# Expert input rows in a routed ViT layer: rows gathered by each turn, or scattered by the tokens into one DRAM region per expert

### What does this kernel compute?

```python
h = tokenise(x)                                     # patches @ W + b, class token, positions
h = layernorm(h + attention(h))                     # h1: causal, rotary, one head
logits = h @ gate
weights, selected = top_k(logits, 2); weights = softmax(weights)
g, u = einsum(h, w1), einsum(h, w3)                 # every expert
eo = einsum(silu(g) * u, w2)
out = layernorm(h + sum over experts of eo * weight) # only the two selected count
```

### What was edited?

A DRAM tensor `x_rows` of 8 regions of 624 rows, and 12 spare rows, takes the place of `h1_rows`. A row has 258 floats: the h1 row, its home row, and its row in `late_rows`. Two DMAs first fill all 4992 region rows with blanks (zeros, and a slot number as the home row). Once the places are known, VectorE works out for each token the two rows it belongs to, and GpSimd issues 12 indirect scatters of up to 112 rows, six for each half of the groups, from `h1_x` and from a copy of it with the second choice's home rows (`h1_x2`). The scatters wait for all eight filling DMAs, blanks and home rows. A turn then loads its rows with one plain DMA into one of three buffers. `slot_tokens`, the gathers, `select` for turns 0 to 6 and the index sums are gone. The transposes for turn 1 now stand behind the down products of turn 0; those of later turns stay ahead of the down products.

```diff
-ZERO_DMAS = 7
+ZERO_DMAS = 6
+HOME_COL, LATE_COL, XW = D, D + 1, D + 2
+REGION = PASSES * SLOTS
+X_ROWS = E * REGION
...
-            sp.wait_ge(s_setup, 3)
-            sp.dma_start(h1_dram[0:SLOTS, :].rearrange("(p r) d -> p r d", r=ST), y_sb[:, 0]).then_inc(s_zeros, 16)
+            sp.wait_ge(s_blank, 2)
+            for t in range(ST):
+                sp.dma_start(x_dram[0:X_ROWS, :].rearrange("(r t p) c -> t p r c", t=ST, p=SLOT_T)[t],
+                             blank[:, t].unsqueeze(1).broadcast_to([SLOT_T, E * PASSES, XW])).then_inc(s_zeros, 16)
+            sp.wait_ge(s_setup, 4)
             for rows, n in ((y_home, 4), (y_late, 2)):
                 for r in range(n):
                     sp.dma_start(rows[SLOTS + r * ZERO_ROWS:SLOTS + (r + 1) * ZERO_ROWS, :].rearrange("(p r) d -> p r d", r=2 * ST),
                                  y_sb[0:ZERO_P].rearrange("p a t d -> p (a t) d")).then_inc(s_zeros, 16)
-            for g in range(NG):
-                finished(sp, g, s_h1, s_h1_late)
-                for p0, p1 in parts(g):
-                    sp.dma_start(h1_dram[SLOTS + g * GT + p0:SLOTS + g * GT + p1, :], h1[p0:p1, g, :]).then_inc(s_h1_dram, 16)
...
+            def load_x(p, e):
+
+                h, w = HALF_W[p], WIDTH[p]
+                sp.dma_start(xg[0:h, p % 3], x_parts[bass.ds(e, 1), 0:w, :].rearrange("o (t p) c -> p (o t) c", p=h)).then_inc(s_xg[p], 16)
             e1 = expert_at(1)
             load_w13(e1, 1)
             load_w2(e1, 1)
+            sp.wait_ge(s_x_rows, 16 * 2 * NG)
+            load_x(1, e1)
+            load_x(0, 0)
             for p in range(E):
                 par = p % 2
                 if p + 2 < E:
                     e = expert_at(p + 2)
                     sp.wait_ge(s_gu_mm, MT * p + MT)
                     load_w13(e, par)
+                    if p > 0:
+                        sp.wait_ge(s_y_dram[(p - 1) % 2], 16 * ST * ((p + 1) // 2))
+                    load_x(p + 2, e)
                     sp.wait_ge(s_y_mm, p + 1)
                     load_w2(e, par)
...
+            def again(g):
+
+                n = GROUP[g]
+                finished(pool, g, s_h1, s_h1_late)
+                pool.tensor_copy(h1_x2[0:n, g, 0:D], h1[0:n, g, :]).then_inc(s_h1_x2, 1)
+
+            def dispatch(b):
+
+                pool.wait_ge(s_row_idx, b + 1)
+                for g in range(*BATCHES[b]):
+                    n = GROUP_P[0] if GROUP[g] == GT else GROUP[g]
+                    for k, rows in enumerate((h1_x, h1_x2)):
+                        pool.indirect_dma_start(x_dram[:, :], bass.IndirectOffsetOnAxis(row_idx[0:n, k, g:g + 1], 0),
+                                                rows[0:n, g, :], None).then_inc(s_x_rows, 16)
...
-            pool.wait_ge(s_h1_dram, 16 * 2 * NG)
-            pool.wait_ge(s_zeros, 16 * ZERO_DMAS)
-            gather(1)
-            for p in range(2, E):
-                gather(p)
-                scatter(p - 2)
-            scatter(LAST - 1)
+            for g in range(NG):
+                again(g)
+            pool.wait_ge(s_tags, 2)
+            pool.wait_ge(s_h1_x2, NG)
+            pool.wait_ge(s_zeros, 16 * (ST + ZERO_DMAS))
+            for b in range(2):
+                dispatch(b)
+            for p in range(LAST):
+                scatter(p)
...
-                    if m == 1 and p == 0:
-
-                        pe.wait_ge(s_sel, 1)
-                        slot_tokens(1, HALF_W[1], tid_b[:, 1]).then_inc(s_idx_mm, 1)
-                    if m == 4 and p == 0:
-
-                        pe.wait_ge(s_sel, 2)
-                        pe.wait_ge(s_home, 1)
-                        slot_tokens(0, HALF_W[0], tid_b[:, 0]).then_inc(s_idx_mm, 1)
+
+            def next_rows(p):
+
+                pe.wait_ge(s_xg[p], 16)
+                rows_transposed(p % 3, HALF_W[p]).then_inc(s_xT_mm, 1)
             for p in range(LAST):
                 par, w = p % 2, WIDTH[p]
                 gates(p)
-                pe.wait_ge(s_xg[1 - par], 16 * ST * (p // 2 + 1))
-                rows_transposed(1 - par, HALF_W[p + 1]).then_inc(s_xT_mm, 1)
-                if p + 2 < E:
-                    pe.wait_ge(s_sel, p + 3)
-                    pe.wait_ge(s_home, p + 2)
-                    slot_tokens((p + 2) % 3, HALF_W[p + 2], tid_b[:, p + 2]).then_inc(s_idx_mm, 1)
+                if p > 0:
+                    next_rows(p + 1)
                 pe.wait_ge(s_w2[par], 16 * (p // 2 + 1))
                 for m in range(DT):
                     ...
                 last.then_inc(s_y_mm, 1)
+                if p == 0:
+                    next_rows(p + 1)
...
+            def row_index(b):
+
+                g0, g1 = BATCHES[b]
+                shape = [GT, g1 - g0, E]
+                link(dve.tensor_tensor(row_at[:, g0:g1], place[:, g0:g1], base.unsqueeze(1).broadcast_to(shape), ALU.add))
+                for k in range(2):
+                    last = dve.scalar_tensor_tensor(out=row_of[:, k, g0:g1], in0=rank[:, g0:g1], scalar=float(k), in1=row_at[:, g0:g1],
+                                                    op0=ALU.is_equal, op1=ALU.mult)
+                link(last)
                 with whole_numbers():
-                    dve.tensor_tensor(home_idx[0:h, p, :, 0], home_f[0:h, p, :], spare[0:h], ALU.max).then_inc(done, 1)
+                    dve.tensor_reduce(row_idx[0:GT, :, g0:g1], row_of[:, :, g0:g1], AX_X, ALU.add).then_inc(s_row_idx, 1)
```

More of the change, by code:

```diff
@@ L44 @@
 ZERO_P = ZERO_ROWS // (2 * ST)
-ZERO_DMAS = 7
+ZERO_DMAS = 6
 TANH_IN = 3
-HOME_ORDER = (1, 0) + tuple(range(2, E - 1))
+HOME_COL, LATE_COL, XW = D, D + 1, D + 2
+REGION = PASSES * SLOTS
+X_ROWS = E * REGION
 LATE = LAST - 1
@@ L67 @@
 C_LT = C_SLOT + ST
-C_TID = C_LT + E * E
-C_TIE = C_TID + 2 * NG
+C_TAG = C_LT + E * E
+C_DUMP = C_TAG + 2 * 2 * NG
+C_BASE = C_DUMP + 2 * NG
+C_TIE = C_BASE + E
 C_NUM = C_TIE + E
@@ L94, in shape_constants @@
     for g in range(NG):
-        token = g * GT + np.arange(128)
-        c[:, C_TID + 2 * g] = token // 4 * 4
-        c[:, C_TID + 2 * g + 1] = token % 4 + SLOTS
+        token = SLOTS + g * GT + np.arange(128)
+        for k in range(2):
+            c[:, C_TAG + 4 * g + 2 * k] = token + k * HOME
+            c[:, C_TAG + 4 * g + 2 * k + 1] = token
+            c[:, C_DUMP + k * NG + g] = X_ROWS + k * NG + g
+    c[:, C_BASE:C_BASE + E] = np.arange(E) * REGION - 1
     c[:, C_TIE:C_TIE + E] = E - 1 - np.arange(E)
@@ L105, in vit_layer @@
 def vit_layer(nc, patches, tok_w, vecs, attn_w, bf, gate, w1, w3, w2, consts, out):
-    h1_dram = nc.dram_tensor("h1_rows", (SLOTS + TOK, D), F32, kind="Internal").ap()
+    x_dram = nc.dram_tensor("x_rows", (X_ROWS + 2 * NG, XW), F32, kind="Internal").ap()
+    x_parts = x_dram[0:X_ROWS, :].rearrange("(e r) c -> e r c", e=E)
     y_home = nc.dram_tensor("home_rows", (SLOTS + 2 * HOME, D), F32, kind="Internal").ap()
@@ L140, in vit_layer @@
         ones_b = sb("ones_b", [GT, GT], BF16)
-        tid_b = sb("tid_b", [GT, E, NG, 3], BF16)
-        tid_now = sb("tid_now", [GT, NG, 3], BF16)
+        tags = cst[0:GROUP_P[0], C_TAG:C_TAG + 4 * NG].rearrange("p (g k c) -> p k g c", k=2, c=2)
+        base = cst[0:GT, C_BASE:C_BASE + E]
+        blank = sb("blank", [SLOT_T, ST, XW])
         ident_b = sb("ident_b", [GT, GT], BF16)
@@ L170, in vit_layer @@
         shift = sb("shift", [GT, NG])
-        h1 = sb("h1", [GT, NG, D])
+        h1_x = sb("h1_x", [GROUP_P[0], NG, XW])
+        h1 = h1_x[0:GT, :, 0:D]
+        h1_x2 = patch_sb[0:GROUP_P[0]].rearrange("p h k t -> p (h k t)")[:, 0:NG * XW].rearrange("p (g c) -> p g c", c=XW)
         h1T = sb("h1T", [128, NG, DT, GT])
@@ L179, in vit_layer @@
         picked_b = sb("picked_b", [GT, NG, E], BF16)
-        pos1 = sb("pos1", [GT, NG, 1])
+        row_at = sb("row_at", [GT, NG, E])
+        row_of = sb("row_of", [GT, 2, NG, E])
+        row_idx = sb("row_idx", [GROUP_P[0], 2, NG], U32)
         place = sb("place", [GT, NG, E])
@@ L194, in vit_layer @@
         most = sb("most", [1, 1], I32)
[L195 to L198, removed]
+        by_turn = sb("by_turn", [GT, NG, 2, E])
+        signed_at = sb("signed_at", [GT, NG, 2])
+        second_at = sb("second_at", [GT, NG])
+        place_last = sb("place_last", [GT, NG])
         l1 = sb("l1", [GT, NG])
@@ L210, in vit_layer @@
         sel0 = rope_t[0:GT].rearrange("p a b c -> p (a b c)")[:, 0:NG * SLOTS].rearrange("p (g s) -> p g s", g=NG)
-        sel = sb("sel", [GT, 3, NG, SLOTS], BF16)
+        sel = sb("sel", [GT, NG, WIDTH[LAST]], BF16)
         selT = sb("selT", [WIDTH[LAST], NG, GT])
         y_last = sb("y_last", [WIDTH[LAST], D])
-        tok_idx = sb("tok_idx", [SLOT_T, 2, ST, 1], U32)
-        home_f = sb("home_f", [SLOT_T, E, ST])
         home_idx = sb("home_idx", [SLOT_T, E, ST, 1], U32)
@@ L220, in vit_layer @@
         w2_sb = sb("w2_sb", [128, 2, MT, D])
-        xg = sb("xg", [SLOT_T, 2, ST, D])
+        xg = sb("xg", [SLOT_T, 3, ST, XW])
         xT = sb("xT", [128, 2, DT, SLOTS])
```

(122 more changed lines are left out.)

6 lines of the change are left out of this document (removed).

### What does the profiler show before the change?

One profiled execution on the slowest core, in us unless ns is written; L12 is line 12 of the kernel. 1 busy time (PEld: TensorE's weight loads), 2 busy tenths in 40 slices (PEclk: granted clock), 3 DMA queues, 4 the chain that ended last, 5 costly groups with the idle time before them and its releaser, 6 DMA issues.

```text
span 191.5 us, 3259 instructions
## 1 busy us (share of the span) xinstructions
PE 179.3 (94%) x1192; PEld 161.4 (84%) x1192; DVE 81.0 (42%) x321; ACT 51.3 (27%) x147; POOL 41.4 (22%) x57
## 2 busy tenths in 40 slices
PE   7989999999999999999999999999999999999810
PEld 3657788757779999999999999999999999999600
DVE  0031785587787430244035315215314213138582
ACT  3000014877011211321132042033032033043581
POOL 2000381020002212122231303403303304030460
PEclk9999999999999999999999999999999999999985
DMA  5999622223029539614951991693595594824103
GB/s 188 356 394 372 268 105 105 103 97 104 0 70 428 209 87 382 227 48 130 368 204 39 340 352 41 240 372 115 195 328 203 202 360 159 227 55 121 30 25 104
DMA packets 10921, 37.13 MB, mean 194 GB/s; under 512 B 2028, under 2 KB 5211, under 8 KB 7703
## 3 DMA queue, kind: packets, MB, share of 16 engines
q1 hardware_dynamic: 9591, 34.48, 50.0%
q0 software_dynamic: 1312, 2.42, 4.2%
HBM read 32.35 MB, written 4.54 MB: 193 GB/s over the span
## 4 chain that ended last, share of the span: by engine, by line
PE 85%; DMA 3%; DVE 3%; SPq 2%; ACT 2%; issue 1%; ACTq 0%; POOLq 0%; POOL 0%; DVEq 0%
PE bank L773 37%; PE bank L872 18%; PE bank L606 4%; DMA patch_sb<-patches 3%; PE bank L595 3%; PE bank L748 3%; PE bank L626 3%; PE bank L739 2%; PE bank L583 2%; PE bank L887 2%; PE bank L684 2%; PE bank L764 2%; PE bank L636 1%; PE bank L756 1%; PE bank L705 1%
## 5 line engine op out<-in xcount | busy, mean ns | idle before, releaser
L773 PE MATMUL bank<-xT,w_sb 128*128 128x208 f32 (+6 forms) x512 | 76.4, 307 | 0.2 <-DVE xT L1341 0.2
L773 PEld LDWEIGHTS bank<-xT,w_sb 128*128 128x128 f32 x512 | 73.8, 190 | 0.5 <-DVE xT L1341 0.5
L1367 DVE TENSOR_TENSOR hid<-gated,bank 128x208 f32<-128x208 f32 (+6 forms) x64 | 21.0, 329 | 76.7 <-ACT gated L1028 76.7
L872 PE MATMUL bank<-hid,w_sb 128*128 128x208 f32 (+5 forms) x224 | 35.0, 314 | 0.0
L1028 ACT ACTIVATE gated<-bank 128x208 f32<-128x208 f32 (+6 forms) x64 | 19.9, 311 | 53.3 <-PE bank L773 53.3
L872 PEld LDWEIGHTS bank<-hid,w_sb 128*128 128x128 f32 x224 | 33.1, 190 | 0.2
L527 POOL DMA_INDIRECT xg<-h_rows,tok_idx x14 | 13.8, 987 | 54.6 <-DVE tok_idx L1255 34.9
L539 POOL DMA_INDIRECT home_rows<-y_sb,home_idx x12 | 11.8, 980 | 37.5 <-issue 30.4
L1009 ACT ACTIVATE yT<-bank 128x416 f32<-128x416 f32 (+5 forms) x7 | 3.2, 462 | 38.6 <-PE bank L872 38.6
L595 PE MATMUL bank<-patch_sb,tok_w_sb 128*128 128x288 f32 x48 | 12.3, 410 | 0.9 <-DMA patch_sb<-patches 0.9
L595 PEld LDWEIGHTS bank<-patch_sb,tok_w_sb 128*128 128x128 f32 x48 | 9.0, 190 | 4.2 <-DMA patch_sb<-patches 1.9
(11 more groups left out here) (137 smaller groups left out, 167.8 us busy)
## 6 DMA issues: line engine op xcount, KB each, us to landing
w_sb<-w SPq DMA_DIRECT2D x24, 1024.0 KB, 6.7
patch_sb<-patches SPq DMA_DIRECT2D x6, 288.0 KB, 5.2
home_rows<-y_sb SPq DMA_DIRECT2D x4, 304.0 KB
patch_sb<-home_rows SPq DMA_DIRECT2D x5, 224.0 KB, 4.5
attn_w_sb<-attn_w SPq DMA_DIRECT2D x1, 1024.0 KB, 8.8
tok_w_sb<-tok_w SPq DMA_DIRECT2D x3, 256.0 KB, 3.8
late_rows<-y_sb SPq DMA_DIRECT2D x2, 304.0 KB
late_tok<-late_rows SPq DMA_DIRECT2D x5, 112.0 KB, 2.2
```

Of the source, the lines that this page charges most:

```text
L773: last = pe.matmul(bank[:, m % 4, which * SLOTS:which * SLOTS + width], w13_sb[:, par, which, c0:c0 + 128], x[:, k, 0:width], start=(k == ...
L872: last = pe.matmul(bank[:, 4, m * w:(m + 1) * w], w2_sb[:, par, t, m * 128:(m + 1) * 128], hid[:, t, 0:w], start=(t == 0), stop=(t == MT - 1))
L1367: dve.tensor_tensor(hid[:, m, 0:w], gated[:, m % 2, 0:w], bank[:, m % 4, SLOTS:SLOTS + w], ALU.mult).then_inc(s_hid, 1)
```

### How fast was the old version?

| | before |
|---|---|
| time, median of 3 | 193.62 us |
| time of the profiled execution | 193.47 us |
| span in its profile | 191.5 us |
| TensorE matmul (PE) busy | 179.3 us, 94% |
| TensorE weight load (PEld) busy | 161.4 us, 84% |
| VectorE (DVE) / ScalarE (ACT) / GpSimd (POOL) busy | 81.0 / 51.3 / 41.4 us |
| chain that ended last | PE 85%; DMA 3%; DVE 3%; SyncE's queue 2%; ACT 2% |
| `slot_tokens`, L748 | PE 7.1 us busy, 3% of the chain |
| gate and up products, L773 | PE 76.4 us busy |
| DMA in all | 37.13 MB, mean 194 GB/s |

### What did the forecast say?

TensorE was taken to bound the kernel where the change acts. From 193.6 us, 5.7 us for the later turn 1, minus 4.3 us saved, plus 2 us for a slow start, gave 197.0 us, range 188.5 to 208.

### What happened to the run time?

Slower: a run takes 8.4% more time than it did.

The changed kernel took 211.80 us (median of 4 runs, 208.54 to 215.67) against 193.44 us for the kernel before (median of 4 runs, 193.07 to 194.51), so it is slower by 18.4 us. The ratio is 1.0843, with a 95% interval of 1.0773 to 1.0913. All times here are medians of all runs, but ratios compare fast runs alone, which leaves out 212.05 and 215.67 us here and makes the loss 16.3 us. The profiled execution took 211.55 us, with a span of 209.4 us.

What follows compares the result with a forecast made beforehand.

Steps and rivals of the forecast that it cites:

- What makes the change slow: Ahead of turn 1: the scatters wait for the DRAM fills, so it starts near 81.5 us instead of 75.8, 5.7 us lost.
- the end of the fills: Fills ahead of the scatters: blanks, then home-row zeros, end near 22 + 19 + 19 = 60 us.
- the time for the blanks: Fill of 4992 rows, 5.15 MB, out of 104 partitions: estimated at 16 to 22 us, with 19 us in the sum.
- The chain behind the fills: Between fills and turn 1: twelve scatters 15 us, last landing 2.6 us, plain load 2.5 us, transposes and copy 1.3 us.
- What the change saves: On TensorE after turn 1 starts: token-number matmuls gone, about 0.87 us in each of five later turns, 4.3 us.
- The clock: TensorE at turn 1: after standing idle for some 8 us it begins slowly, which costs 2 us.
- The way to the other side: Blanks at full rate overlap the home-row zeros, fills end by 52 us, turn 1 not held up: 187.5 us; faster 0.27.
- The range: Time of the whole changed kernel: 188.5 to 208 us around the predicted 197 us.

### Why the prediction had the direction right and the size wrong

- **What makes the change slow.** The prediction said that the DRAM fills ahead of the scatters hold up turn 1. They do, and they are the main cause of the 18.4 us. The changed kernel writes 5.15 MB of blanks and then the home-row zeros through one queue, the first scatter of h1 rows waits for all of them, and they land at 70.5 us, 15 us after all else that it waits for was ready. TensorE waits 20.7 us, and turn 1 starts at 95.5 instead of 75.8 us. With only a third of the blanks the changed kernel took 195.19 instead of 211.80 us, and turn 1 started at 79.0 us. The blanks added alone to the kernel before brought that from 193.59 to 210.85 us.
- **The step that failed: the end of the fills, by the time for the blanks.** The prediction took 22 us for the start of the fills, 19 us for the blanks and 19 us for the zeros behind them, and got an end at 60 us; it was 70.5 us. These 10.5 us are most of the 14.8 us that the time was off (211.80 against 197.0 us). The blanks ran from 21.2 to 50.0 us, 28.8 us instead of 19: that is 9 us of it. The zeros needed 20.5 us from there, against 19. At the rate that the blanks had until 40 us (233 GB/s at a DMA share of 0.83) 5.15 MB are 22 us, an estimate that would have ended them near 43 us. But their DMA engines did not finish together: the share fell in steps from 0.83 at 40 us to 0.25 at 48 us, and 7 us lie between the first piece of the zeros and the last row of the blanks. The scatters had to wait for the last landing of all, so a mean rate gave too early an end. The kernel before had shown this in small: I read the end of its zeros at 41 us, where the share fell, and the last of them landed at 44.1 us. Why some engines were later was not found, and no run tests it.
- **How many engines a fill gets.** The Trainium skill, "DMA: Bandwidth & Descriptors", section "Why a DMA increments its semaphore by 16 and not by 1", says that a transfer is spread over the largest number up to 16 that divides the slowest dimension, other than 1, of both its sides. By that rule it is 4 engines for 76 partitions and 13 for 104. The trace agrees: shares of 0.25 and 0.83, against 4/16 and 13/16. With the blanks cut to a third and the zeros written from 64 and 32 partitions, the share during the zeros was 0.90 and most of them were written in about 10 us. With all the blanks, that way of writing the zeros brought the changed kernel from 211.80 to 198.94 us.
- **The chain behind the fills** (twelve scatters, their landing, the load, the transposes) was sized 3.6 us short: predicted 21.4 us from the end of the fills to the start of turn 1, measured 25.0 us. Issue of the twelve scatters took 15.7 us instead of 15, and 1.0 us passed ahead of the first, where I had none. The load followed the end of the issue by 3.7 us instead of 2.6 us, and it took 2.9 us instead of 2.5; transposes and copy took 1.7 instead of 1.3 us. 10.5 + 3.6 = 14.1 us are what turn 1 started later than predicted (95.5 against 81.5 us).
- **What the change saves** was forecast rightly. From the start of turn 1 the kernel needed 113.9 us instead of 115.7 us, although its first 16 matmuls took 5.37 instead of 2.98 us: 1.8 + 2.4 = 4.2 us, against 4.3 us predicted for the five groups of token-number matmuls (`slot_tokens`) behind the start of turn 1.
- **The clock.** I gave it 2 us, which was near the measured cost by luck: it was meant for a wait of some 8 us, and the wait was 20.7 us. The cost also varies for one length: after waits of 5.0 and 5.1 us, in the two runs with a third of the blanks, the first 16 matmuls of turn 1 took 4.6 and 5.9 us, against 2.98 us before. TensorE's granted clock was 0.50 from 77 us until turn 1 had begun, its 1.2 GHz level. With TensorE kept busy through the stall by matmuls on unused data it stayed at 1.00, and transposes and first matmuls of turn 1 took 2.7 us less.
- **The way to the other side was wrong as well.** It said that with fills done by 52 us turn 1 would not be held up and the time would be 187.5 us. With a third of the blanks their last piece ran until 52.3 us, and the time was 195.19 us; with the zeros written through more engines as well they were done at about 41 us, and it was 195.39 us. I had overlooked that the scatters also wait for the second tag copy, at 55 us; the scatters, their landing and the load then take until 77.3 us. TensorE waits 5.0 us and turn 1 starts at 79.0 us, 3.2 us later than before, and its first 16 matmuls take 1.6 us more at the lower clock. Together, 4.8 us, that is more than the 4.3 us saved.
- **The range** ended at 208 us. The top of my estimate for the blanks, 22 us, left room for 3 us there, and 9 us were needed. In this serial chain each us by which the fills end later moves the start of turn 1 by a us: it came 25.0, 24.9 and 24.7 us after the end of the fills where that was at 70.5, 58.9 and 67.5 us. So the range needed a wider upper side.

### What carries over to other kernels?

Before a tensor in DRAM is laid out with room for the worst case, count the bytes that must be cleared, the DMA engines that each fill really gets (a transfer out of 76 partitions kept 0.25 of them busy, out of 104 partitions 0.83), and what stands behind them in the same queue; the first reader waits for the last landing. A saturated TensorE gains from each matmul taken away only as long as its next input comes in time: here 7 us of matmuls were traded for a serial chain of 22 us of scatters and a load, and even with small fills turn 0 did not cover the last 5 us of it. When a wait is shortened, look for the next one. With the scatters waiting for the blanks only, and no longer for the zeros, they started 16.6 us earlier but their rows landed only 11.4 us earlier, and the kernel took 201.42 us.

### What did the runs show of the hardware that I had not expected?

- An indirect scatter of 37 rows took GpSimd 1.35 us to issue, one of 112 rows 0.94 us.
- The same last scatter landed 4.9 us after its issue when the zeros and the weights of turn 1 were done, and 10.1 us after it when weights were still being moved.
- The zeros in rows of 1 KB showed a DMA share of 0.90 but only 207 GB/s; the weights, in larger pieces, 425 GB/s at 1.02. In pieces of 4 KB with a share of 0.25 they had run at 104 GB/s. So the wider form halved their time, and did not cut it to a quarter; the number of engines and the size of the pieces were changed together:

```profile
32.00:36.00 4.00, 4.00 (x29) 3.35 (x28) 2.08 (x17) 3.23 (x13) 0.00 (x0) 1.00 0.90 207
```

That window is of the changed kernel with a third of the blanks and the zeros written from 64 and 32 partitions.

- Runs of the changed kernel spread over 7.1 us (208.54 to 215.67), of the kernel before over 1.4 us. The end of the fills moved from one execution to another: it was 70.5 us in the profile of the changed kernel and 67.5 us in that of the same kernel with TensorE kept busy, whose fills are the same.
